# Two recurrent layers on one core: one projection for q, k, gate and logits, values projected once, one gate transpose, the group norm regrouped, and a written-out order per engine

**Profiler page.** The page is one execution under the profiler, slowest core; times in us unless marked ns, Lnnn a source line. Parts: engine busy times, 40 slices in busy tenths (PEclk is TensorE's granted clock), DMA queues, the critical chain, the costliest instruction groups (busy, mean ns, idle before and its releaser), DMA issues.

```text
span 138.2 us, 3553 instructions
## 1 busy us (share of the span) xinstructions
PE 117.9 (85%) x1128; PEld 105.0 (76%) x1128; DVE 96.0 (70%) x335; ACT 82.2 (60%) x222; POOL 93.2 (67%) x148
## 2 busy tenths in 40 slices
PE   0174769699899989999999999999999699899980
PEld 0151438469789989988998899889999699899860
DVE  0536717559849985997699769976986774591652
ACT  4116084796597469547955795579437723934470
POOL 7331333927799779987998799779958996992020
PEclk9999999999999999999999999999999999999997
DMA  4999000000320060105010500050007100600011
GB/s 130 279 394 296 0 0 2 0 0 9 97 58 0 7 140 12 45 2 149 17 28 2 154 23 22 7 150 23 19 7 151 39 5 17 178 0 5 2 38 38
DMA packets 9378, 8.79 MB, mean 64 GB/s; under 512 B 728, under 2 KB 8848, under 8 KB 9360
## 3 DMA queue, kind: packets, MB, share of 16 engines
q1 hardware_dynamic: 9216, 8.39, 21.6%
q10 hardware_dynamic: 144, 0.18, 0.6%
HBM read 7.46 MB, written 1.11 MB: 62 GB/s over the span
## 4 chain that ended last, share of the span: by engine, by line
DVE 29%; PE 18%; POOL 18%; issue 17%; ACT 8%; DMA 6%; DVEq 1%; POOLq 0%; SPq 0%; ACTq 0%
DVE scan L920 6%; DVE gated_h L1027 5%; POOL rstd L1219 5%; POOL qk L1258 4%; DVE masked L1058 4%; POOL g_b L1280 3%; DVE by_cos L963 3%; POOL qk L1259 3%; PE ps L582 3%; PE ps L520 2%; DMA x_sb<-x 2%; DMA gate_wide<-gate_rows 2%; ACT xn L680 2%; PE ps L414 1%; PE ps L505 1%
## 5 line engine op out<-in xcount | busy, mean ns | idle before, releaser
L1268 POOL TENSOR_TENSOR y_rstd<-y_vare,neg_half 128x16 f32<-128x16 f32 x7 | 20.4, 2913 | 0.6
L680 ACT ACTIVATE xn<-x_sb,shift,rstd 128x128 f32<-128x128 f32 x32 | 14.0, 485 | 8.9 <-POOL shift L1222 7.4
L582 PE MATMUL ps<-w_sb,gated_h 128*128 128x128 f32 x128 | 15.7, 276 | 0.0
L582 PEld LDWEIGHTS ps<-w_sb,gated_h 128*128 128x128 f32 x128 | 14.9, 192 | 0.2 <-DVE gated_h L1036 0.2
L1247 POOL TENSOR_TENSOR gated<-scan,ffn_silu 128x256 f32<-128x256 f32 x8 | 5.8, 727 | 10.4 <-DVE scan L920 10.4
L1219 POOL TENSOR_TENSOR rstd<-var,neg_half 128x2 f32<-128x2 f32 x16 | 11.3, 705 | 1.3
L1027 DVE SCALAR_TENSOR_TENSOR gated_h<-ps,neg_b_down,gate_wide 128x256 f32<-128x256 f32 x28 | 11.5, 473 | 0.2 <-DMA gate_wide<-gate_rows 0.2
L1258 POOL TENSOR_TENSOR qk<-by_cos,by_sin 128x256 f32<-128x256 f32 x8 | 6.8, 844 | 7.3 <-DVE by_cos L963 3.3
L520 PE MATMUL ps<-q_wide,kT 64*128 64x128 f32 x128 | 9.3, 284 | 1.6 <-ACT qT L765 1.6
L1058 DVE TENSOR_TENSOR masked<-ps,c_sb 128x512 f32<-128x512 f32 x16 | 10.2, 677 | 0.0
L520 PEld LDWEIGHTS ps<-q_wide,kT 64*128 64x128 f32 x128 | 7.8, 187 | 2.6 <-issue 1.9
(11 more groups left out here) (181 smaller groups left out, 389.4 us busy)
## 6 DMA issues: line engine op xcount, KB each, us to landing
gate_wide<-gate_rows SPq DMA_DIRECT2D x14, 256.0 KB, 4.0
out<-out_sb SPq DMA_DIRECT2D x16, 64.0 KB, 1.6
tab<-tables SPq DMA_DIRECT2D x1, 896.0 KB, 7.4
w_sb<-w SPq DMA_DIRECT2D x1, 770.0 KB, 5.6
x_sb<-x SPq DMA_DIRECT2D x2, 320.0 KB, 8.3
x_sb<-x SPq DMA_DIRECT2D x3, 128.0 KB, 3.2
w_sb<-w SPq DMA_DIRECT2D x1, 260.0 KB, 4.2
sel_sb<-selector SPq DMA_DIRECT2D x1, 256.0 KB, 8.2
```

Of the source, the lines that this page charges most:

```text
L582: mm = pe.matmul(bank_up(p)[:, half(b)], gated_h[:, c, half(b)], V["up"][:, c * DIM:(c + 1) * DIM], start=False, stop=(c == DOWN - 1), ski ...
L680: ins = act.activation(xn[:, b, :], buffer[:, b, p, :], ACT.Identity, bias=shift[:, b:b + 1], scale=rstd[:, b:b + 1])
L1268: pool.tensor_tensor(y_rstd[:], y_vare[:], neg_half[:], ALU.pow).then_inc(S["y_rstd_r"], 1)
```

**Old kernel.**

- median of three runs: 140.01 us
- the profiled execution: 139.96 us, span 138.2 us
- busy over the span: PE 117.9 us (85%), DVE 96.0 (70%), POOL 93.2 (67%), ACT 82.2 (60%)
- instructions: 3553, of them 1128 matmul records
- granted TensorE clock: 0.993
- chain that ended last: DVE 29%, PE 18%, POOL 18%, issue 17%, ACT 8%, DMA 6%

**Computes.**

```python
xn = layernorm(x)
delta = sigmoid(xn @ W_delta.T + b_delta); value = xn @ W_value.T + b_value
state = (1 - delta) * state + delta * value            # scan over 1024 steps
x = x + state_of_each_step * silu(xn @ ternary(weight).T * alpha + bias)
xn = layernorm(x)
Q, K = xpos(xn @ W_Q), xpos(xn @ W_K, downscale=True); V = xn @ W_V
Y = ((Q K^T) * decay) V                                # causal, per head
Yn = (Y - mean) / sqrt(var + 1e-5) * gn_weight + gn_bias
s = (silu(xn @ W_G) * Yn) @ W_O
gates = softmax of the two largest of xn @ w_gate, 0 elsewhere
m = sum over experts of gates * 0.5 * (relu(xn @ Wd + bd) @ Wu + bu)
out = x + s * silu(m)
```

**Modification.** The five parts, in words:

1. **Merged projection.** q, k, gate and logit weights lie side by side (392 columns), and `project_qkg` does one product per batch into banks 3 and 4, one bank per batch. Before it was 256 and 136 columns in two helpers, banks 3 and 2.
2. **Values once.** `project_v` makes 2 products in place of 4, into half of bank 2; ScalarE then moves them to the other half of the partitions (`v_split_out` has four copies in place of two). The double copy `xn1T_twice` is gone.
3. **One gate transpose.** The gates of both batches lie in one tile, 32 columns apart, and are transposed together; bias of the experts in one product of 256 columns; the gates leave by two DMA writes in place of one; tables that depend on it are wider.
4. **Group norm.** y times the norm's weight, times the inverse root, plus the bias (`group_shift`, new), times g_silu, in place of g_w and g_b made from g_silu. g_silu has three buffers. Epsilon is a 17th column of y_sq.
5. **Order.** Each stream is one written-out list of calls in place of `step`; the order differs from pair to pair. On TensorE, `need` drops a wait already made, and `free_bank…` waits for every reader of a bank before it is written. Values, v_chunk, v_split and gatesT have two buffers.

```diff
@@ TensorE
+            def free_bank2():
+                need("ffn_silu_r", issued["ffn"])
+                need("v_chunk_r", issued["v"])
+                need("v_split_r", issued["v"])
+                need("gatesT_r", issued["gates"])
+            def free_banks34():
+                need("rot_sin_r", issued["qkg"])
+                need("g_silu_r", issued["qkg"])
+                need("logits_r", issued["qkg"])
+                need("gated_h_r", issued["down"])
+            def project_qkg(p):
+                need("w1_early_in", 16)
+                need("xn1T_full_r", p + 1)
+                split_weights_ready(p, 1)
+                free_banks34()
+                for b in range(BATCH):
+                    dst = bank_qkg[:, b, 0:QKG]
...
             def project_v(p):
-                for b in range(BATCH):
-                    for k in range(CHUNKS):
-                        n = b * CHUNKS + k
-                        mm = pe.matmul(bank_v[:, n * DIM:(n + 1) * DIM], xn1T_twice[:, n, :, :].rearrange("p h t -> p (h t)"),
-                                       w_v[:], start=True, stop=True)
+                for b in range(BATCH):
+                    mm = pe.matmul(bank_v[:, half(b)], xn1T_full[:, p % 2, half(b)], w_v[:], start=True, stop=True)
...
             def experts_down(p):
-                pe.wait_ge(S["rot_sin_r"], through(p + 1))
+                free_banks34()
...
             def turn_gates(p):
-                for b in range(BATCH):
-                    mm = pe.transpose(bank_f[:, half(b)], gates[:, b, :], C["identity"])
-                mm.then_inc(S["gates_T"], 1)
+                pe.transpose(bank_gate, gates[:], C["identity"]).then_inc(S["gates_T"], 1)
...
             def experts_up(p):
+                pe.matmul(bank_up(p), gatesT[:, p % 2, :], (V["b_up"] if last(p) else b_up[:]),
+                          start=True, stop=False, skip_group_check=True).then_inc(S["bias_z"], 1)
...
+            project_qkg(4); project_v(4); add_to_state(3, 1)
+            turn_y(2); read_out(3); output(2); experts_down(3); turn_x(6); turn_qk(4); add_to_state(4, 0); turn_x1(5)
+            project0(6); project_ffn(6); score(4); experts_up(3); turn_gates(4); project_qkg(5); project_v(5); turn_y(3)
...
+            experts_down(6); add_to_state(7, 0); output(5); score(7); experts_down(7); experts_up(6); read_out(7)
+            turn_y(6); spread_last_gates(7); output(6); experts_up(7); turn_y(7); output(7)
@@ ScalarE
-                chunks = bank_t.rearrange("p (n o t) -> p n o t", o=1, t=CHUNK).to_broadcast([P, BATCH * CHUNKS, 2, CHUNK])
-                act.copy(xn1T_twice[:], chunks).then_inc(S["xn1T_twice_r"], 1)
+                if p > 0:
+                    act.copy(xn1T_of[p % 2][0][:], bank_t)
+                act.copy(xn1T_full[:, p % 2, :], bank_t).then_inc(S["xn1T_full_r"], 1)
...
+                for k in range(CHUNKS):
+                    for h in range(2):
+                        ins = act.copy(spots[64 * h:64 * h + 64, :, k, :, h, :], of_heads[64 * k:64 * k + 64, :, :, h, :])
@@ VectorE
             def gate_silu(p):
                 dve.wait_ge(S["sig_g_r"], p + 1)
-                if p > 0:
-                    dve.wait_ge(S["g_b_r"], p)
+                if p >= LAG:
+                    dve.wait_ge(S["gated_y_r"], p - LAG + 1)
...
             def logits_out(p):
-                dve.wait_ge(S["sig_g_r"], p + 1)
+                dve.wait_ge(S["qkg_z"], p + 1)
...
+            recurrence(5, 1); recurrence(5, 0); silu0(5); weigh(3); mask_scores(3, 1); state_out(3, 0)
+            mask_scores(3, 0); residual0(5); norm1_stats(5); moe_out(2); norm1_moments(5); rotate(4); logits_out(4)
+            rank_logits(4); gate_silu(4); combine(2); norm0_moments(7); group_weigh(3); state_out(3, 1)
+            group_variance(3); top_two(4); state_out(4, 0); gate_hidden(3); take_two(4); silu0(6); mask_scores(4, 1)
@@ GpSimd
-                pool.tensor_tensor(g_w[:], g_silu[:], wide(V["gn_w"]), ALU.mult).then_inc(S["g_w_r"], 1)
-                pool.tensor_tensor(g_b[:], g_silu[:], wide(V["gn_b"]), ALU.mult).then_inc(S["g_b_r"], 1)
+            def group_shift(p):
+                pool.tensor_tensor(y_b[:], y_norm[:].rearrange("p (b h) d -> p b (h d)", b=BATCH), bias, ALU.add).then_inc(S["y_b_r"], 1)
...
+                pool.tensor_tensor(gated_y[:], y_b[:], g_silu[:, p % LAG], ALU.mult).then_inc(S["gated_y_r"], 1)
@@ SyncE
-                sp.dma_start(gate_rows, gatesT[0:EXPERTS, :]).then_inc(S["gate_rows_w"], 16)
+                for b in range(BATCH):
+                    sp.dma_start(gate_rows[:, b * P:(b + 1) * P], gatesT[SIDE * b:SIDE * b + EXPERTS, p % 2, :]).then_inc(S["gate_rows_w"], 16)
```

More of the change, by code:

```diff
@@ L23 @@
+from collections import Counter
 from contextlib import ExitStack
@@ L188, in two_layers @@
         sig_g = sb("sig_g", BATCH, DIM)
[L189 to L191 removed]
+        g_silu = sb("g_silu", LAG, BATCH, DIM)
         logits = sb("logits", BATCH, 2 * EXPERTS - 2)
@@ new lines, in _ @@
+            recurrence(3, 0); recurrence(3, 1); mask_scores(1, 1); norm0_stats(5, 0); norm0_moments(5); rotate(2)
+            norm0_stats(6, 0); mask_scores(1, 0); moe_out(0); logits_out(2); rank_logits(2); residual0(3)
+            norm1_stats(3); norm1_moments(3); gate_silu(2); group_variance(1); group_weigh(1); top_two(2)
+            norm0_stats(6, 1); combine(0); state_out(1, 1); take_two(2); gate_hidden(1); silu0(4); weigh(2)
+            state_out(2, 0); mask_scores(2, 0); driven(4); recurrence(4, 1); recurrence(4, 0); norm0_moments(6)
@@ new lines, in _ @@
+            rank_logits(4); gate_silu(4); combine(2); norm0_moments(7); group_weigh(3); state_out(3, 1)
+            group_variance(3); top_two(4); state_out(4, 0); gate_hidden(3); take_two(4); silu0(6); mask_scores(4, 1)
+            driven(6); weigh(4); recurrence(6, 1); recurrence(6, 0); mask_scores(4, 0); moe_out(3); rotate(5)
+            residual0(6); logits_out(5); rank_logits(5); norm1_stats(6); combine(3); norm1_moments(6); top_two(5)
+            state_out(4, 1); group_weigh(4); take_two(5); gate_silu(5); group_variance(4); gate_hidden(4); weigh(5)
@@ new lines, in _ @@
+            silu0(7); mask_scores(5, 0); driven(7); mask_scores(5, 1); recurrence(7, 0); recurrence(7, 1)
+            state_out(5, 0); moe_out(4); rotate(6); residual0(7); norm1_stats(7); logits_out(6); rank_logits(6)
+            norm1_moments(7); top_two(6); take_two(6); state_out(5, 1); weigh(6); gate_silu(6); group_variance(5)
+            state_out(6, 0); group_weigh(5); combine(4); gate_hidden(5); mask_scores(6, 0); mask_scores(6, 1)
+            logits_out(7); rank_logits(7); rotate(7); top_two(7); take_two(7); weigh(7); moe_out(5); gate_silu(7)
```

749 lines of the change are left out of this document (301 added, 448 removed).

**Forecast.** TensorE, 97% busy, was taken to bound the pair, with VectorE's queue full too. Six intervals 7.2, start 0.5 and end 0.9 sum to 8.6 us off the profiled 139.96, 0.05 under the median of 140.01: 131.4, range 127 to 136.

**Outcome.** Faster: a run takes 5.3% less time than it did.

The changed kernel takes 132.42 us (median of 4 runs, 131.88 to 132.82) against 139.96 for the kernel before on the same chip: ratio 0.9466, interval 0.9415 to 0.9517, faster. The forecast was 131.4, range 127 to 136.

What follows compares the result with a forecast made beforehand.

Steps and rivals of the forecast that it cites:

- Merged products: TensorE, merged projection: six 392-column matmuls take 1.19 us, growing with columns from 256; saves 0.31 a pair, up to 0.72.
- Gates: TensorE, per pair: one gate transpose for two, 0.11 us after 0.22 before; saves 0.11.
- Bias: TensorE, per pair: one 256-column bias product for two of 128 takes 0.43 us after 0.54, bounds 0.27 and 0.54; saves 0.11.
- either alone would leave the other: Steady part: only taking time from TensorE, or only untying VectorE, would leave the other engine at about 13.5 us a pair.
- rival C: Two shared banks: experts_down(p−1) waits for g_silu(p), making the kernel slower, 143.4 us; chance 0.05.
- Start: Start of the kernel: read_out's predecessors and projections of pairs 2 and 3 fill TensorE's idle time; +0.5 us, bounds −0.5 and +1.5.
- End: Last stage: earlier reciprocal gives 0.5 us net of y_b, output(5) and experts_down(7) filling waits 0.4; 0.9 gained, bounds −0.4 and 2.5.
- A: VectorE becomes the bound, as GpSimd and VectorE get in each other's way: period 13.1, 135.0 us; chance 0.16.
- A2: A VectorE instruction waits for GpSimd's whole power (2.92 us) once a pair: period 14.5, 143.4 us; chance 0.02.
- B: The gate transfer ends last, a wait of 0.3 to 0.7 us a pair: 134.9 us; chance 0.10.
- D: Better: the wide product does not grow (another 0.4 us a pair) and the ends give 3.0: 127.4 us; chance 0.12.
- E: No change: removed stalls only move and TensorE's saving becomes idle; period 13.6, 139.5 us; chance 0.03.

Runs made afterwards that it cites:

- the fixed order: The changed kernel's work, banks and waits with all five engines' lists put back to the step order of the kernel before; 144.79 us.
- The first: Changed work in the old step order, with logits copy and g_silu on VectorE and the gate's sigmoid on ScalarE moved earlier; 143.42 and 144.0 us.
- the second: On top of the old-order kernel with logits copy, g_silu and gate's sigmoid earlier: gates' transpose ahead of the up products, its copy and transfer earlier; 149.84 us.
- the two that moved what stands around the turn of x: Old step order, three helpers earlier: gates ahead of up and turn of x behind the rotation's transposes, 149.76 us; or read_out behind output, 149.86 and 150.11.
- the four local changes of the fixed order: Changed work, old step order: three helpers earlier, 143.42 and 144.0 us; then gates ahead of up, 149.84; turn of x later too, 149.76; or read_out behind output, 149.86, 150.11.
- nearly the same kernel whose clock stays at 1.00: The changed kernel with four useless products on zeros on TensorE between project_ffn(1) and turn_x1(0); 131.98 us.

**Why the prediction was right, and where not.**

The range held and the main step was right: TensorE bounds the pair, and less work on it shortens the pair. The parts were less good than the total. Cut at `score`, the forecast had the start 0.5 too low, the six intervals 1.2 and the end 0.6 too high. So the 8.6 us forecast come to 7.3, and a part of that closeness is errors that cancel.

**TensorE per pair.** Values 0.45 forecast, 71.43 to 71.87 measured: 0.44 left of 0.90, right. Merged products: 1.19 forecast from growth with the columns, 1.16 measured, saving 0.34 for 0.31; the upper bound was the right one. Gates: one transpose, 69.90 to 70.08, 0.18 to its successor against 0.22 for two, so 0.04 rather than 0.11. Bias: 67.58 to 68.12, 0.54 as before; this term (0.11) was wrong, for the halved weight loads saved nothing here. Together about 0.84 instead of 0.98, which fits a busy time of 7.0 us less in the whole, 0.88 a pair.

**Period.** 12.5 forecast. From score(1) to score(6) (40.98 to 103.54, before 41.99 to 109.30) the mean of five intervals is 12.51, where it was 13.46: the period is as forecast. The saving is 0.95 to 1.0 a pair and not 1.2, because the forecast took all six intervals of the kernel before as 13.7 long, which holds only for the middle ones. Single intervals of the explicit order say little: its marks are 12.24 and 12.32 apart for pairs 4, 5 and 6, and 10.3 and 14.4 elsewhere, as helpers move across them. TensorE's idle time is 0.40 a pair between the marks (0.54 before), more than the 0.25 that I had left to it. The 0.84 of work and this 0.14 of idle time come to 0.98 a pair, close to the 5.96/6 at `score`.

**VectorE and the order.** That both stalls can go was right, and "either alone would leave the other" nearly so. The rows that the prediction rests on leave out TensorE's wait of 0.30 at the turn of x, and it did not see what this wait belongs to: a loop from the turn of gated0 through VectorE's residual, statistics and update, in front of whose end stood just the work that the change takes away. With the changed kernel's own list TensorE waits for the update only once between the marks, for 0.2. The prediction priced the many whole-bank waits at nothing in its forecast and put them into rival C, at 0.05, as a wait of experts_down for g_silu. In the explicit order such a wait doesn't occur, so C fell as a forecast of this kernel. In the fixed order it does (0.42 a pair), but the larger wait there is the old one at bank 0; that the same work gives 144.79, near C's 143.4, is chance. The wait at experts_down, that of gated_h for the gate transfer and that at the turn of x were each aimed at in a run of their own. The first took the period from 14.08 to 13.8; the second, on top of it, took the time to 149.84; the two that moved what stands around the turn of x have a period of 14.5. So the changed work alone, in the old order, costs 4.8 us, and the lists give 12.4 back. What the lists would give with the old work was not run, so the 7.5 us can't be split between work and order, beyond the 0.62 a pair that comes back when the values and the merge are undone. Which moves of the lists carry the gain stays open too: the four local changes of the fixed order all stayed above 143.

**Start.** Forecast 0.5 gained; 1.01 gained at `score`, and 0.40 lost at the mark, where five helpers more stand ahead. The forecast was too low, and took the clock as given: in this profile it fell to 1.2 GHz from 20 to 23 us. In the profile of nearly the same kernel whose clock stays at 1.00 pair 1's mark is at 31.38, 0.86 earlier.

**End.** Forecast 0.9 gained, 0.33 gained from `score(7)` on (0.25 lost from the mark on, where experts_up(5) has moved in); this term was mis-sized. The last stretch, all engines:

```profile
119.87 0.61 PE L564 MATMUL ps<-v_split,masked 128*64 128x32 f32 x16
...
122.72 1.22 DVE L980 TENSOR_TENSOR gated_h<-hidden,ps 128x1024 f32<-128x1024 f32 x1 [0.38 <-issue]
...
123.86 0.25 DVE L1037 RECIPROCAL y_rstd<-y_root 128x16 f32<-128x16 f32 x1
124.00 1.86 PEld L582 LDWEIGHTS ps<-w_sb,gated_h 128*128 128x128 f32 x16 [0.89 <-DVE gated_h L980]
...
125.06 0.42 DVE L1049 TENSOR_TENSOR gated_y<-y_b,g_silu 128x256 f32<-128x256 f32 x1
...
125.97 0.41 PE L380 MATMUL ps<-c_sb,gated_y 128*128 128x128 f32 x2
...
128.07 0.42 DVE L1053 TENSOR_TENSOR out_sb<-update,x_sb 128x256 f32<-128x256 f32 x1
```

The reciprocal starts 123.86 − 120.48 = 3.4 after the last read_out, as forecast (3.3) and 0.9 sooner than before. But from its start to the end of the last residual it is 4.63, against 3.76: 0.43 for y_b, which was counted, and 0.49 because gated_y is ready at 125.48 and its transpose stands behind the up products until 125.97. Those start only at 124.00, when the last gated_h is done. I had followed VectorE's queue to the end and not what stands ahead of turn_y(7) on TensorE. Nor did the filling of the last stage give 0.4: from score(7) to the end of the last read_out it is 6.49 against 6.72, with turn_gates(7) gone from it. Up to there 0.23 is gained, then 0.91, then 0.87 lost.

**Rivals.** A: VectorE was busy 11.2 and 11.1 in two stretches of 12.5, not over 12.5; its copies of the needles stayed at 0.15 to 0.19 in all pairs, and the two scans of a pair take 1.27 to 1.39 from pair 3 on, where most took 1.45. A2: the period is 12.5 and not 14.5; VectorE's update at 50.19 takes 0.40 under the power that runs from 50.01 to 52.91, as elsewhere. B: gated_h never waited for the gate transfer; its waits, twice, were for experts_down on TensorE. D needed a product that doesn't grow with its columns, and E that TensorE stays idle: both fell with the rows above: TensorE is busy 97%.

**What to carry to other kernels.**

When work is taken from the bounding engine, look at where in its stream it stands. In front of a wait on a loop through another engine it comes back as a longer wait; here 1.0 us of work (0.27 of the values and the 0.72 of project_g) was taken out of such a stretch, and it became 0.24 shorter. So run the new work in the old order too: if it is slower, the order has to be changed with it.

A wait that the profile names at one instruction of a closed loop over several engines can be only the loop's slack, as it was here at the turn of x. Before moving a helper, follow all that is queued behind it on its own engine, at its new place as well as at its old one.

When two kernels differ in order, a span that is cut at a landmark also shows the work that has moved across it. Cut at a second landmark, or count what stands on each side, before saying where a gain was made.

**What was not expected of the hardware.**

A split (fp32r) product costs 0.12 us for 136 and for 256 columns, and 0.178 for 392. Granted clock: 0.50 from 20 to 23 us in the changed kernel's profile and 1.00 in that of kernels that do nearly the same there; the 392-column fp32 products, four of them, take 2.60 and 1.55 us. It shows in a mark 0.86 earlier but hardly in the median: runs of the changed kernel at a mean clock of 0.987 took 131.88 and 132.03, those at 0.98 took 132.8.

One product of 256 columns with one weight load took the same 0.54 us for a pair's bias as two of 128 columns with two.
